# Second norm of a graph network: six search buffers instead of three, counts four blocks behind, a clearing moved

## The edit

The tile `piece` and its semaphores get six slots instead of three; the ring of x1 keeps three. GpSimd may therefore run six blocks ahead of the counts. VectorE and ScalarE count block k-4, not k-2, after their work for block k, and the last four blocks, not two, after the loop. The clearing of `wide`, GpSimd's first instruction, is moved behind the gathers of block 0. No transfer and no operation is added or left out.

```diff
--- before.py
+++ after.py
@@ -1640,6 +1640,8 @@
     with ExitStack() as ctx:
         m = Mem(nc, ctx)
         RING = 3
+        AHEAD = 6
+        BEHIND = 4
         wg = m.sb("wg", [P, KC, TROW])
         att = m.sb("att", [P, 2, GW])
         prod = m.sb("c_prod", [P, 2, KC, GW])
@@ -1652,7 +1654,7 @@
         rs = m.sb("c_rs", [P, 2, SUB, 2])
         off = m.sb("c_off", [P, 2, SUB])
         wide = m.sb("c_wide", [P, 2, SUB, TWIDE])
-        piece = m.sb("c_piece", [P, RING, SUB, PIECE], U16)
+        piece = m.sb("c_piece", [P, AHEAD, SUB, PIECE], U16)
         junk_v = m.sb("c_junk_v", [P, 2, PIECE], BF16)
         junk_a = m.sb("c_junk_a", [P, 2, PIECE], BF16)
         above = m.sb("c_above", [P, NT])
@@ -1665,7 +1667,7 @@
                                       "xfT", "h", "row"))
         above_s, seen_v, seen_a, last_s = (m.sem("c_" + n) for n in ("above", "seen_v", "seen_a", "last"))
         bias_s = m.sem("c_bias_s")
-        got = [m.gather_sem(f"c_got{s}") for s in range(RING)]
+        got = [m.gather_sem(f"c_got{s}") for s in range(AHEAD)]
         out_1 = [m.sem(f"c_out_1{s}") for s in range(RING)]
         out_f = [m.sem(f"c_out_f{s}") for s in range(2)]
         out_g = [m.sem(f"c_out_g{s}") for s in range(2)]
@@ -1697,16 +1699,17 @@
 
             @block.gpsimd
             def _(pool):
-                pool.memset(wide[:], 0.0).then_inc(clear_s, 1)
                 for g in range(NB):
-                    if g >= RING:
-                        pool.wait_ge(seen_v, 2 * (g - RING + 1))
-                        pool.wait_ge(seen_a, 2 * (g - RING + 1))
+                    if g == 1:
+                        pool.memset(wide[:], 0.0).then_inc(clear_s, 1)
+                    if g >= AHEAD:
+                        pool.wait_ge(seen_v, 2 * (g - AHEAD + 1))
+                        pool.wait_ge(seen_a, 2 * (g - AHEAD + 1))
                     for j in range(SUB):
                         t = g * SUB + j
-                        pool.indirect_dma_start(out=piece[q, g % RING, j], out_offset=None, in_=K.gat_dst,
+                        pool.indirect_dma_start(out=piece[q, g % AHEAD, j], out_offset=None, in_=K.gat_dst,
                                                 in_offset=bass.IndirectOffsetOnAxis(ap=K.gat_last[q, t:t + 1], axis=0)
-                                                ).then_inc(got[g % RING], 16)
+                                                ).then_inc(got[g % AHEAD], 16)
 
             @block.vector
             def _(dve):
@@ -1738,12 +1741,12 @@
                                              ).then_inc(off_s, 1)
 
                 def inside(g):
-                    dve.wait_ge(got[g % RING], 64 * (g // RING + 1))
+                    dve.wait_ge(got[g % AHEAD], 64 * (g // AHEAD + 1))
                     if g:
                         dve.wait_ge(seen_v, 2 * g)
                     for j in range(2):
                         t = g * SUB + j
-                        dve.tensor_scalar(junk_v[q, j], piece[q, g % RING, j], above[q, t:t + 1], None, ALU.is_lt, ALU.add,
+                        dve.tensor_scalar(junk_v[q, j], piece[q, g % AHEAD, j], above[q, t:t + 1], None, ALU.is_lt, ALU.add,
                                           accum_out=place[q, g, j:j + 1]).then_inc(seen_v, 1)
 
                 dve.tensor_scalar(above[:], K.iota[:, 0:NT], float(TN), K.part[:], ALU.mult, ALU.add).then_inc(above_s, 1)
@@ -1768,9 +1771,9 @@
                     if k + 1 < NB:
                         statistics(k + 1)
                     scales(k)
-                    if k >= 2:
-                        inside(k - 2)
-                for g in range(NB - 2, NB):
+                    if k >= BEHIND:
+                        inside(k - BEHIND)
+                for g in range(NB - BEHIND, NB):
                     inside(g)
                 dve.wait_ge(seen_a, 2 * NB)
                 dve.tensor_scalar(place[q, :, 2:4], place[q, :, 2:4], -0.5, 0.5 * PIECE, ALU.mult, ALU.add).then_inc(last_s, 1)
@@ -1813,12 +1816,12 @@
                              ).then_inc(row_s, 1)
 
                 def inside(g):
-                    act.wait_ge(got[g % RING], 64 * (g // RING + 1))
+                    act.wait_ge(got[g % AHEAD], 64 * (g // AHEAD + 1))
                     if g:
                         act.wait_ge(seen_a, 2 * g)
                     for j in range(2, SUB):
                         t = g * SUB + j
-                        act.activation(junk_a[q, j - 2], piece[q, g % RING, j], ACT.Sign, bias=minus[q, t:t + 1],
+                        act.activation(junk_a[q, j - 2], piece[q, g % AHEAD, j], ACT.Sign, bias=minus[q, t:t + 1],
                                        accum_out=place[q, g, j:j + 1]).then_inc(seen_a, 1)
 
                 roots(0)
```

## What the kernel has to compute

```python
x = x + gcn(xn, edges) + attention(xn)
y = layernorm(x)                       # the second norm
h = y @ W_gat                          # 16 columns: 4 heads x 4 experts
a_src, a_dst = (h * att_src).sum(-1), (h * att_dst).sum(-1)
# softmax of leaky_relu(a_src[src] + a_dst[dst]) over the edges of each dst, weighted sum of h[src]
# layer norm of it, mean over heads, top 2 of 4 experts, softmax of the two
out = x + sum(gate[e] * (gelu(y @ W1[e] + b1[e]) @ W2[e] + b2[e]))
```

## Where the time went without the edit

| | us |
|---|---|
| Median of three runs | 4555.46 |
| Profiled execution | 4542.3 |
| Its span | 4540.4 |
| First instruction of the second norm | 2551.10 |
| Last one (`gat_last`) | 2745.10, 0.21 long |
| ScalarE in the stage: read-outs of the counts, 50 | 9.8 |
| Next stage's first gather on GpSimd | 2748.42 |

### Its profile

How to read it: one execution, slowest core, us unless ns; L and a number is a source line. 1 busy time by engine, 2 the same in 40 slices (tenths; PEclk the granted TensorE clock), 3 DMA queues, 4 the chain that set the end, 5 groups by cost and what they waited for, 6 DMA issues and landing times. The chain is left out here.

```text
span 4540.4 us, 41529 instructions
## 1 busy us (share of the span) xinstructions
PE 3398.4 (75%) x11935; PEld 2257.3 (50%) x11935; DVE 2494.4 (55%) x6393; ACT 979.3 (22%) x1988; POOL 3119.4 (69%) x3120
## 2 busy tenths in 40 slices
PE   6578888888788887555555577999999999500487
PEld 3365455555555655333333464666666666300255
DVE  8747766666688767665444561333333333322476
ACT  6662222222100000000000262222222222100232
POOL 4417777777777777777777466777777777776720
PEclk9899999999888988777776557999999999755788
DMA  7454444444455554333335675343434434322687
GB/s 218 136 141 145 130 126 130 128 132 133 125 143 150 156 153 116 106 104 103 103 103 94 133 230 160 108 126 117 116 114 117 117 113 116 99 63 57 143 207 190
DMA packets 243744, 590.50 MB, mean 130 GB/s; under 512 B 69874, under 2 KB 126743, under 8 KB 238142
## 3 DMA queue, kind: packets, MB, share of 16 engines
q0 software_dynamic: 134096, 314.40, 26.1%
q1 hardware_dynamic: 109421, 273.44, 21.2%
HBM read 444.13 MB, written 143.36 MB: 129 GB/s over the span
## 5 line engine op out<-in xcount | busy, mean ns | idle before, releaser
L1043 POOL DMA_INDIRECT g_rows<-table,gcn_srcT x1664 | 1670.6, 1004 | 519.4 <-issue 487.1
L1109 PE MATMUL g_ps<-g_rows,g_hot 128*125 128x256 f32 x3328 | 1054.4, 461 | 471.1 <-issue 276.6
L1939 POOL DMA_INDIRECT n_rows<-gtab,so_own x1122 | 1093.8, 975 | 341.9 <-issue 341.9
L1381 DVE TENSOR_TENSOR acc<-acc,g_ps 125x256 f32 x1664 | 696.8, 419 | 743.3 <-PE g_ps L1109 606.9
L1109 PEld LDWEIGHTS g_ps<-g_rows,g_hot 128*125 128x125 f32 x3328 | 705.4, 225 | 782.3 <-issue 449.4
L1879 PE MATMUL p_ph<-f_xfT,f_w 128*128 128x500 f32 x1344 | 576.2, 584 | 31.5 <-DMA f_xfT<-xfT_d 31.5
L1885 PE MATMUL p_py<-f_w,f_hh 128*125 128x256 f32 x2688 | 590.4, 379 | 0.0
L1885 PEld LDWEIGHTS p_py<-f_w,f_hh 128*125 128x125 f32 x2688 | 504.5, 188 | 101.1 <-issue 27.4
L2082 DVE TENSOR_TENSOR p_ob<-p_py,p_xb 125x512 f32<-125x512 f32 x168 | 115.6, 691 | 699.0 <-PE p_py L1885 695.8
L1879 PEld LDWEIGHTS p_ph<-f_xfT,f_w 128*128 128x128 f32 x1344 | 256.2, 191 | 315.7 <-issue 310.5
L2110 ACT ACTIVATE f_hh<-p_ph,f_b 128x500 f32<-128x500 f32 x336 | 221.2, 677 | 616.2 <-PE p_ph L1879 615.9
(11 more groups left out here) (341 smaller groups left out, 4001.3 us busy)
## 6 DMA issues: line engine op xcount, KB each, us to landing
o_d<-p_ob SPq DMA_DIRECT2D x21, 1920.0 KB
z_ob<-o_d SPq DMA_DIRECT2D x21, 1920.0 KB
g_rows<-table,gcn_srcT POOLq DMA_INDIRECT x1664, 2.8
n_rows<-gtab,so_own POOLq DMA_INDIRECT x1122, 2.5
gout<-n_o SPq DMA_DIRECT2D x33, 408.0 KB
xnT_d<-a_xnT SPq DMA_DIRECT2D x25, 500.0 KB, 2.9
m_area<-xnT_d SPq DMA_DIRECT2D x25, 500.0 KB, 3.8
qT_d<-m_area SPq DMA_DIRECT2D x25, 500.0 KB, 2.8
```

The lines of the kernel that those rows point to most:

```text
L1043: pool.indirect_dma_start(out=rows[:, g % RING, j], out_offset=None, in_=K.table, in_offset=bass.IndirectOffsetOnAxis(ap=K.gcn_srcT[:, 4 * ...
L1109: mm = pe.matmul(ps[q, p % 4, b], hot[:, g % 4, 2 * j + b], rows[:, g % RING, 2 * j + b], start=True, stop=True, skip_group_check=True)
L1381: dve.tensor_tensor(a, a, ps[q, p % 4, b], ALU.add).then_inc(add_s, 1)
L1939: pool.indirect_dma_start(out=rows[:, c % 3, j], out_offset=None, in_=K.gtab, in_offset=bass.IndirectOffsetOnAxis(ap=K.gat_src[:, c * W + ...
```

## On the chip

Change in run time: -0.32%.

The kernel after the change took 4541.66 us (median of ten runs, 4526.10 to 4553.68), the one before, run beside it, 4553.41 us (ten runs). The ratio is 0.9968 with a 95% interval of 0.9954 to 0.9983, which is 15 us less, between 8 and 21. The profiled execution took 4528.52 us, its span is 4526.6 us.

The account below looks back on a forecast made before the run. Nothing saturated in the second norm; waits for buffers and gathers stall TensorE about 25 us. Last count ends near 2721 instead of 2744.5, 24 us less; minus 2 us for DMA queueing, 22 us: 4533 us, range 4521 to 4546.

Parts of the forecast that it names:

- The main cause: Second norm: GpSimd idles 28.0 and 7.9 us until counts free a buffer; VectorE then stands 66.2 us until gathers land.
- What the stage loses, the kernel loses: The second norm runs alone between two block boundaries, 2551 to 2745 us, so the kernel should lose its lost length whole.
- Once six buffers are full, GpSimd waits about 6 us at block 6, then keeps its own 6.1 us a block: GpSimd's gathers in the second norm: one wait of about 6 us, then 19 blocks, last landing near 2716 us.
- 25 blocks of 5.95 us, 148.8 us of TensorE: TensorE's stretch in the second norm needs 148.8 us without late gathers, so about 25 us of it are stalls.
- 2 us off for fuller transfer engines: DMA engines go from 0.79-0.81 to about 0.9 busy; later x1 stores may hold VectorE, taking 2 us off the gain.
- Counts four blocks behind: Gathers are wanted four blocks late, some 24 us; ScalarE's tail behind TensorE is four blocks of counts, 6.4 us.
- The clearing: Moving it gives GpSimd about 1 us at the stage's start, off the path; ScalarE needs the tile only after 2565.

## Looking back

### Why the prediction was right

The forecast was faster, 4533 us within 4521 to 4546; measured were 4541.66 us, or 15 us under the kernel before where 22 were forecast. The direction and its reason held; two sizes did not.

- **The main cause.** The gathered rows of the search had three buffers; GpSimd waited for counts to free them, and VectorE for late gathers. With six, VectorE's waits for gathers fell from 66.2 to 11.7 us, and the stage (from the first instruction of the second norm to the next stage's first gather) from 197.3 to 181.6 us. With six buffers alone, and the counts and the clearing where they had been, it was 182.0 us: the buffers are all of the gain.
- **What the stage loses, the kernel loses.** Right: 15.7 us in the stage, 15 us (8 to 21) in the kernel. In the profiled executions what follows the stage took 1792.0 us before and 1790.8 after.
- **Once six buffers are full, GpSimd waits about 6 us at block 6, then keeps its own 6.1 us a block.** Right: it waited 5.96 us there, off the path, and 3.7 us more near the end, in the wake of the late rounds.
- **25 blocks of 5.95 us, 148.8 us of TensorE.** Too short by 2.8 us. This took the first block for an ordinary round (TensorE's time from one block to the next). The one run in which no round was longer than 5.96 us, with only an eighth of the array xfT stored, needs 151.6 us from the first transposes to the last matmuls, because nothing overlaps the first block's copies; so the stalls to be won were 22.5 us, not 25.
- **2 us off for fuller transfer engines.** The term that was mis-sized: it measured 6.4 us, in four late rounds near the end. The engines did go to 0.89 busy, against the 0.9 of the forecast, and as long as only that was so every round took 5.95 us. What the forecast did not have is that the late gathers are dear. The list has 17 entries on average for a node below 8192 and one, its self loop, for each above, since the edges are drawn below 8192. A gather serves one tile of 125 nodes, one on each partition; so from tile 66 of the 100 on, its 125 partitions read the same one or two rows of 374 entries, where they read six or so before. In the kernel after, the gathers' share of the transfer engines went from 24.1% to 42.9% with no more packets. The trace of the kernel before had it too, 19.8% and later 32.3%, in its view of the queues, which the forecast did not draw on. With the late gathers directed to other rows the share stayed at 23.6%, the late rounds shrank to 0.6 us and the stage to 175.9 us. With only an eighth of xfT stored the gathers were about as dear (40.7%) and no round was late. So the late rounds need both: dear gathers and nearly full engines, which together make the stores late. That the sharing of rows makes them dear, and not the place of those rows, rests on the kernel in which each quarter of the partitions reads a copy of its own: the share was 27.0% and the stage 177.6 us there. No run reads a shared row elsewhere in the table.
- **Which buffer is short.** The profile after puts 32.4 us on stores of x1. With a fourth buffer for it that wait fell to 6.9 us and the stage stayed at 181.6 us, with the waits at the next stores. Storing x1 a block earlier did the same, at 183.7 us.
- **Counts four blocks behind.** The forecast charged them with a longer tail and credited them with slack. Against six buffers with the counts two behind they made the tail longer by 2.8 us (7.1 to 9.8) and the late rounds 2.8 us less (9.2 to 6.4), so in sum they brought nothing. Four buffers with the counts two behind took 180.6 us, three buffers with the counts four behind 204.7 us, longer than before, as each buffer is then freed two blocks later.
- **The clearing.** Off the path as forecast: 182.1 us with it back in first place.

Put together, from the stage's lengths: TensorE's stretch 174.1 to 158.0 us, 16.1 less; its start 0.4 us earlier; the tail behind it 9.0 to 9.8 us, 0.8 more. That is 15.7 us. The tail grew so little because the short one of before held waits for the last gathers (5.1 and 4.7 us of VectorE). The 22 us of the forecast shrank by 2.8 for the first block and 4.4 for the late rounds; the rest, 0.9 the other way, is in its start and its tail.

### What to carry to other kernels

When a consumer stands a fixed number of blocks behind its gathers, count the buffers first: moving the consumer back without adding buffers frees them later, and made this kernel slower. Before buying a buffer for the store that the profile after names as late, look at what the queues' shares do over the stage: if one queue takes more engine time for the same packets, the cause lies there, and another buffer only hands the wait on. For gathers by index, ask how many partitions share a row at each point of the data; copies of a small table, one for each group of partitions, brought 4 us of the stage here, and the whole kernel's time shows no cost of writing them.

### What the runs showed of the hardware

Gathers in which all partitions read one or two rows of 748 bytes held the transfer engines nearly twice as long as such gathers from about six rows: 42.9% against 23.6% of 16 engines in the same part of the stage, with 1766 and 1891 packets. It followed the indices: shared rows from tile 20 on raised the share to 44.2% where the change shows 24.1%, and four copies of the table brought it down to 27.0%. The indices are not all of it: the first pass over the shared rows took 25.5% (18.6% in the change), the next pass over the same ones 43.6% (25.2%). What in the memory or the engines serves such reads slowly no run here shows, nor does one read a shared row elsewhere than at the end of the table.

The Trainium skill, page "DMA: Bandwidth & Descriptors", section "Latency and other measured facts", reports another case in which addresses decide: rows of the partitions at a pitch of 4 MiB and more halve the rate, and it takes channels hit in step for the likely cause, without proof. Reads of one and the same row may be a kin of that; no run here tests a pitch.

The load of the engines alone did not slow TensorE's rounds up to 0.89 busy, at 270 GB/s over 50 us; late rounds began where the share rose to 0.92 at 245 GB/s. The fall of the rate came first: from 2667 to 2684 us it was 242 GB/s at 0.89, with every round still 5.95 us.
